# Mixers of the first layer: mask added by four products of 64 rows and 64 columns, with a new order of the mixers' work

**Trace summary.** One profiled execution on the slowest core, in us unless ns is written; L12 is line 12 of the kernel. 1 busy time (PEld: TensorE's weight loads), 2 busy tenths in 40 slices (PEclk: granted clock), 3 DMA queues, 4 the chain that ended last, 5 costly groups with the idle time before them and its releaser, 6 DMA issues. The chain is left out here.

```text
span 480.6 us, 9886 instructions; the slowest of 8 cores (475.2 to 480.6 us)
## 1 busy us (share of the span) xinstructions
PE 396.8 (83%) x3448; PEld 237.5 (49%) x3448; DVE 352.3 (73%) x1025; ACT 235.0 (49%) x474; POOL 206.2 (43%) x285
## 2 busy tenths in 40 slices
PE   3772867679999999999996998999979687896784
PEld 1431543233544544443444987888857532452243
DVE  5546765899898998988834499988886159974813
ACT  1157753659787866676674243343333110521241
POOL 4277845777175211312021399888886200001001
PEclk9855788899999999999999799999999988999998
DMA  6595436432423112303000821111101020011000
GB/s 139 143 223 155 127 112 193 113 101 74 140 81 87 52 39 58 93 9 89 2 24 1 221 75 44 46 45 53 57 25 57 11 66 2 1 34 33 2 1 11
DMA packets 46120, 34.14 MB, mean 71 GB/s; under 512 B 6316, under 2 KB 42078, under 8 KB 45944
## 3 DMA queue, kind: packets, MB, share of 16 engines
q1 hardware_dynamic: 44040, 32.63, 25.2%
q10 hardware_dynamic: 2032, 0.89, 0.7%
HBM read 21.62 MB, written 0.26 MB: 46 GB/s over the span
## 5 line engine op out<-in xcount | busy, mean ns | idle before, releaser
L1209 DVE CUSTOM_DVE_ANT_0 m_masked<-m_ring,m_maskq 128x256 bf16<-128x256 f32 x192 | 68.7, 420 | 5.2 <-PE m_ring L1360 4.6
L1082 ACT ACTIVATE m_E<-m_Sc 128x1024 f32<-128x1024 f32 x64 | 62.1, 1021 | 16.1 <-PE m_Sc L1394 15.9
L426 PE MATMUL c_L<-held_c_phi,xT 128*128 128x128 f32 x512 | 64.8, 282 | 0.9 <-PEq L803 0.9
L426 PEld LDWEIGHTS c_L<-held_c_phi,xT 128*128 128x128 f32 x512 | 63.4, 199 | 3.7 <-issue 1.3
L331 ACT ACTIVATE c_E<-c_L 128x1024 f32<-128x1024 f32 x32 | 32.8, 1024 | 53.1 <-PE c_L L437 51.1
L1026 ACT ACTIVATE m_W<-m_W,m_bs 128x128 f32<-128x128 f32 (+1 forms) x128 | 46.3, 445 | 8.8 <-POOL m_W L940 8.1
L368 DVE TENSOR_REDUCE c_M<-c_L 128x128 bf16<-128x1024 f32 x32 | 38.7, 1209 | 13.3 <-PE c_L L426 13.3
L299 POOL TENSOR_TENSOR c_half_sum<-c_E 128x512 f32<-128x512 f32 x32 | 40.5, 1266 | 13.2 <-ACT c_E L331 11.5
L940 POOL TENSOR_TENSOR m_W<-m_W,m_future 128x256 f32<-128x256 f32 x56 | 39.2, 736 | 12.2 <-DMA m_W<-gates_g_dram 12.2
L1394 PE MATMUL m_Sc<-m_maskk,held_identb 128*128 128x512 bf16 x128 | 38.7, 384 | 0.0
L1407 PE MATMUL m_ring<-m_E,m_bV 128*32 128x256 f32 x512 | 33.2, 384 | 0.4 <-DVE m_mx L1209 0.3
(11 more groups left out here) (304 smaller groups left out, 808.8 us busy)
## 6 DMA issues: line engine op xcount, KB each, us to landing
m_W<-gates_g_dram SPq DMA_DIRECT2D x28, 256.0 KB, 4.1
c_We<-in_c_W SPq DMA_DIRECT2D x16, 256.0 KB, 2.7
m_bq<-m_bparts SPq DMA_DIRECT2D x48, 64.0 KB
m_bk<-m_bparts SPq DMA_DIRECT2D x48, 64.0 KB
m_aq<-m_aparts SPq DMA_DIRECT2D x48, 32.0 KB, 2.3
m_ak<-m_aparts SPq DMA_DIRECT2D x48, 32.0 KB, 2.2
xT<-in_xT SPq DMA_DIRECT2D x4, 256.0 KB, 6.4
x_all<-in_x SPq DMA_DIRECT2D x1, 1024.0 KB, 12.7
```

The lines of the kernel that those rows point to most:

```text
L426: mm = pe.matmul(L[:, u % RING, b, :], xT[:, b, tt * P:(tt + 1) * P], phi[:, c * P:(c + 1) * P], start=b % 4 == 0, stop=True, skip_group_c ...
L1082: act.activation(E[:, (2 * g + kt) % 4, :, :], Sc[:, i, :].rearrange("p (j q) -> p j q", j=GJ), ACT.Exp, scale=SCALE).then_inc(pair_free[i ...
L1209: ins = dve.tensor_tensor_reduce(masked[:, at, c, :], src[:, c * S:(c + 1) * S], maskq[:, qt], 1.0, -3e38, ALU.add, ALU.max, mx[:, qt, col ...
```

**Timings so far.**

- time, median of 3 runs: 486.79 us (482.86, 486.79, 492.9)
- profiled execution: time, span of its slowest core: 482.4 us, 480.6 us (core 1)
- spans of the eight cores: 475.2 to 480.6 us
- PE busy: 396.8 us (83%)
- DVE busy: 352.3 us (73%)
- ACT busy: 235.0 us (49%)
- POOL busy: 206.2 us (43%)
- share of the 16 DMA engines, main queue: 25.2%

**Reference program.**

```python
q = (Q @ wq.T).reshape(N, Lq, H, HD).transpose(0, 2, 1, 3)
kk = (K @ wk.T).reshape(N, Lq, H, HD).transpose(0, 2, 1, 3)
v = (V @ wv.T).reshape(N, Lq, H, HD).transpose(0, 2, 1, 3)
score = jnp.einsum('bhqd,bhkd->bhqk', q, kk) / jnp.sqrt(jnp.float32(HD))
score = jnp.where(mask == 0, -jnp.inf, score)
weights = jax.nn.softmax(score, axis=-1)
attn = jnp.einsum('bhqk,bhkd->bhqd', weights, v)
```

**Change tried.** The identity products of 128 rows become products of 64 rows and 64 columns of the array: for each of the two banks, one product writes partitions 0 to 63 and one writes partitions 64 to 127. Bank i takes its operands from rows 64 i to 64 i + 63, so that both halves of the mask must lie in both halves of the partitions. Eight DMAs of SyncE (`g.halves`) make those copies, `halves_q` and `halves_k`, once; PE waits for them where it waited for DVE's masks. DVE builds the mask by keys once instead of twice. All places of the order, and so the uses of the PSUM banks and the order of the loads for the next stage (`g.phi`), are worked out anew. The number of sequences whose maxima PE masks stays 2.

```diff
@@ -613,43 +613,44 @@
 PLACES = {
-    "a.qk0": (0, 12, 39, 68, 101, 152, 187, 245,), "a.gates1": (1, 32, 63, 97, 202, 218, 278, 346,), "g.x0": (2,),
...
-    "a.causal0": (26, 45, 48, 61, 126, 141, 193, 241,), "g.first3": (27,),
...
-    "a.scale0": (36, 83, 109, 143, 156, 239, 313, 344,), "g.masks0": (37,),
...
-    "g.context0": (129,), "b.max0": (131, 180, 207, 283, 321, 378, 403, 437,),
...
+    "a.qk0": (0, 14, 39, 53, 105, 129, 175, 242,), "a.gates0": (1, 42, 91, 115, 179, 225, 269, 369,),
...
+    "b.max6": (138, 173, 245, 299, 347, 390, 426, 454,), "g.context0": (141,), "g.halves0": (142,),
...
@@ -713,7 +714,8 @@
         mask32 = held["mask"]
         maskq = sc.sb("maskq", [P, TT, S], BF16)
         masked = sc.sb("masked", [P, 4, 2, S], BF16)
-        maskk = sc.sb("maskk", [P, TT, 2, S], BF16)
+        maskk = sc.sb("maskk", [P, TT, S], BF16)
+        halves_q, halves_k = (sc.sb(f"halves_{n}", [P, 2, TT, S], BF16) for n in "qk")
         ctxT = sc.sb("ctxT", [P, B, S])
         bxT = sc.sb("bxT", [P, S])
         z, zu = sc.sb("z", [P, 2, S]), sc.sb("zu", [P, 2, S])
@@ -738,11 +740,11 @@
         a_stack_in = [sc.sem(f"a_stack_in{i}") for i in range(2)]
         b_stack_in = [sc.sem(f"b_stack_in{i}") for i in range(NB)]
         g_in = [sc.sem(f"g_in{i}") for i in range(NW)]
-        (cleared, ones_set, masks, ctx_in, chain, a_rest, b_rest, a_middle, b_middle, a_first, b_first, a_parts_done,
+        (cleared, ones_set, masks, halves_in, ctx_in, chain, a_rest, b_rest, a_middle, b_middle, a_first, b_first, a_parts_done,
          zeroed, b_zeroed, future_set, bs_done, arg_done, w_done, p_done, h_ve, h_rstd, h_done, opened, scaled, a_ve, a_rstd, a_x_done, b_parts_done,
          mrow, xres_done, b_ve, b_rstd, b_x_done, spare) = (
             sc.sem(n) for n in (
-            "cleared", "ones_set", "masks", "ctx_in", "chain", "a_rest", "b_rest", "a_middle", "b_middle", "a_first",
+            "cleared", "ones_set", "masks", "halves_in", "ctx_in", "chain", "a_rest", "b_rest", "a_middle", "b_middle", "a_first",
             "b_first", "a_parts_done", "zeroed", "b_zeroed", "future_set", "bs_done", "arg_done", "w_done", "p_done", "h_ve", "h_rstd", "h_done", "opened", "scaled",
             "a_ve", "a_rstd", "a_x_done", "b_parts_done", "mrow", "xres_done", "b_ve", "b_rstd",
             "b_x_done", "spare"))
@@ -817,6 +819,15 @@
 
                 def masks_of_b(b, n):
                     held.load(sp, "b")
+
+                def halves_of_masks(b, n):
+
+                    for at, (src, dst) in enumerate(((maskk, halves_k), (maskq, halves_q))):
+                        sp.wait_ge(masks, at + 1)
+                        for i in range(2):
+                            for j in range(2):
+                                sp.dma_start(dst[HALF * i:HALF * i + HALF, j], src[HALF * j:HALF * j + HALF])\
+                                    .then_inc(halves_in, 16)
 
                 def contexts(b, n):
                     sp.dma_start(ctxT[:], w["ctxT"].rearrange("b d n -> d b n")).then_inc(ctx_in, 16)
@@ -876,7 +887,7 @@
                         sp.dma_start(bq[b % NB][row:row + 1], nmT[PAIRS * half:PAIRS * half + PAIRS, :])\
                             .then_inc(mrow, 16)
 
-                walk({"a.gates": maxima_of_gates, "g.loads": masks_of_b, "g.context": contexts, "g.x": load_x, "g.phi": load_c,
+                walk({"a.gates": maxima_of_gates, "g.loads": masks_of_b, "g.halves": halves_of_masks, "g.context": contexts, "g.x": load_x, "g.phi": load_c,
                       "a.send": send_a, "b.send": send_b, "b.mrow": max_rows})
 
             @block.gpsimd
@@ -1107,9 +1118,9 @@
 
                 def masks_of_b(b, n):
                     held.wait(dve, "b")
-                    for dst, n in ((maskq[:], 0), (maskk[:, :, 0, :], 1), (maskk[:, :, 1, :], 1)):
-                        dve.tensor_scalar(dst, mask32[:, n], 0, -BIG, ALU.is_equal, ALU.mult).then_inc(masks, 1)
-                    dve.wait_ge(masks, 3)
+                    for dst, n in ((maskk, 1), (maskq, 0)):
+                        dve.tensor_scalar(dst[:], mask32[:, n], 0, -BIG, ALU.is_equal, ALU.mult).then_inc(masks, 1)
+                    dve.wait_ge(masks, 2)
 
                 def first_maxima(b, n):
 
@@ -1345,13 +1356,25 @@
                                        start=True, stop=True)
                     mm.then_inc(done, 1)
 
+                def add_mask(banks, halves):
+
+                    last = {}
+                    for j in range(2):
+                        for i, dst in enumerate(banks):
+                            rows = slice(HALF * i, HALF * i + HALF)
+                            last[i] = pe.matmul(dst[HALF * j:HALF * j + HALF], identb[rows, rows],
+                                                halves[rows, j, :].unsqueeze(1).broadcast_to([HALF, 2, S]),
+                                                start=False, stop=True, skip_group_check=True)
+                    return last
+
                 def maxima(b, n):
 
                     g, qt = n // TT, n % TT
                     q, k = bq[b % NB], bk[b % NB]
                     if n == 0:
                         pe.wait_ge(b_stack_in[b % NB], B_SENT * (b // NB + 1) + 32)
-                        pe.wait_ge(masks, 3)
+                    if b == 0:
+                        pe.wait_ge(halves_in, 16 * 8)
                     banks = [fill(pe, f"b.max{n}", b, f".{half}") for half in range(2)]
                     by_pe = b < MASKED_BY_PE
                     for c in range(2):
@@ -1362,9 +1385,10 @@
                                            skip_group_check=True)
                             if c and not by_pe:
                                 mm.then_inc(done, 1)
-                    for dst, done in banks if by_pe else []:
-                        pe.matmul(dst, identb[:, :], maskq[:, qt].unsqueeze(1).broadcast_to([P, 2, S]), start=False,
-                                  stop=True, skip_group_check=True).then_inc(done, 1)
+                    if by_pe:
+                        last = add_mask([dst for dst, done in banks], halves_q[:, :, qt])
+                        for half, (dst, done) in enumerate(banks):
+                            last[half].then_inc(done, 1)
 
                 def max_row(b, n):
 
@@ -1390,11 +1414,8 @@
                                 at = 512 * half + c * S
                                 pe.matmul(Sc[:, i, at:at + S], k[rows, 2 * g + c, kt * P:(kt + 1) * P],
                                           q[rows, 2 * g + c, :], start=c == 0, stop=False, skip_group_check=True)
-                        for half in range(2):
-                            mm = pe.matmul(Sc[:, i, 512 * half:512 * half + 512], identb[:, :],
-                                           maskk[:, kt].rearrange("p c q -> p (c q)"), start=False, stop=True,
-                                           skip_group_check=True)
-                        mm.then_inc(pair_full[i], 1)
+                        last = add_mask([Sc[:, i, 0:512], Sc[:, i, 512:1024]], halves_k[:, :, kt])
+                        last[1].then_inc(pair_full[i], 1)
 
                 def outputs_b(b, g):
 
```

**Estimate beforehand.** The prediction took PE to bound the mixers, DVE close behind; 6 to 8 us from the 140 us stretch and 2 to 3 us from the tail made about 10 us off 486.8, likeliest 476.5 us, range 467 to 486 us.

**Outcome.** The edit cost 2.1% of the run time.

| | changed | before |
|---|---|---|
| first comparison, median | 496.06 us (490.5 to 497.53, 4 runs) | 489.85 us (4 runs) |
| ratio, 95% interval | 1.0209 [1.0123, 1.0294] | |
| second comparison, median | 490.64 us (480.87 to 497.45, 10 runs) | 485.08 us (25 runs) |
| ratio, 95% interval | 1.0012 [0.9951, 1.0073] | |
| profiled execution, slowest core | 494.9 us (core 6) | 480.6 us (core 1) |

The account below looks back on a forecast made before the run.

Parts of the forecast that it names:

- Where the change acts: In the mixers, bound by PE from 100 to 240 us: PE busy for 134.3 of 140 us, DVE for 125.5.
- the size of the saving: Mask products on PE: a piece falls from 0.86 to 0.45 to 0.6 us, 20 to 32 us less PE work in all.
- The step that failed: Mixers: the 140 us stretch falls to 132 to 134 us, 6 to 8 us gained, and the tail gives 2 to 3 us.
- The tail from 240 to 262 us: End of the mixers, PE busy for 19.5 of 22 us and DVE for 9.2: 2 to 3 us gained.
- what limits the gain: DVE's work stays in the 140 us stretch, which therefore can't fall under 125.5 us.
- The copies, put at nothing: The eight copies of the mask were called small, with no time given for them.
- The new order, thought to move things either way: In the first 100 us, which wait for loads and chains, the new order moves them a few us either way.
- The path to the other side: New order delays early sequences or DVE, and quarter products do not overlap: about 492 us; slower by over 2% had chance 0.08.

**Why the prediction was wrong.**

It said 476.5 us, faster, by three steps: the mask products become 20 to 32 us cheaper on PE; about 10 us of that shorten the mixers, since PE bounds them; and the new order and the eight copies move the start by a few us either way, counted as nothing. Measured were medians of 496.06 us (ratio 1.0209 [1.0123, 1.0294]) and, with more executions, 490.64 us (ratio 1.0012 [0.9951, 1.0073]).

**Where the change acts was right, the size of the saving was not.** The four quarter products do run together: four that are listed with 0.40 us each pass in 0.34 us. But scores and mask still differ in form (64 by 128 and 64 by 64), and each change still costs about 0.1 us: 0.33 us for the scores, where 0.22 us is their time next to products of the same form, and 0.34 us for the mask. A piece went from 0.86 to 0.67 us, 0.2 us in place of the forecast 0.25 to 0.4; over 80 pieces that is 16 us in place of 20 to 32, and the two groups of mask products lost 14 to 15 us of listed time. PE's busy time between the first maxima and the next stage, in which products side by side count once, fell by 8 to 10 us. The Trainium skill, page "TensorEngine Tiling (Array Packing)", section "Key Properties", says that a change of tiling mode drains the engine; the trace agrees with it as far as time shows, with about 0.1 us more for the scores ahead of a product of another form.

**The step that failed is that a shorter PE shortens the mixers by about 10 us.** Between the first maxima and the next stage PE's busy time fell from 169.1 to 160.9 us and the stretch from 185.7 to 185.5 us (160.3 and 184.2 us in a second profile). Two effects are in that. With the quarter products in the old order, 8.0 us less of busy PE shortened the stretch by 2.2 us, not much more than the 1.3 us by which two profiles of one kernel differ; in the new order 9.5 to 10.1 us less shortened it by 4.5 to 5.8 us, but that order by itself, with the old mask products, had made it 4.3 us longer. The tail from 240 to 262 us, from which 2 to 3 us were expected, had PE busy for 19.8 us in place of 19.5. PE waits in many short steps of a fixed order, and the time it gave up became waiting: PE's waits in the stretch rose from 16.1 to 23.8 us (means of eight cores), those for DVE's maxima from 5.0 to 8.3 us, those for ACT from 4.0 to 9.9 us. Rows of each kernel, some of PE's longest waits in the stretch (before on core 4, then changed on core 4):

```profile
PE m_ring L1360 <- DVE m_mx L1209: 2.7, 4, 1.5
...
PE m_ring L1360 <- DVE mh_r L1161: 2.4, 1, 2.4
```

```profile
PE m_ring L1383 <- ACT m_aparts L1001: 5.1, 1, 5.1
PE m_ring L1383 <- DVE m_mx L1220: 3.1, 6, 0.7
```

The prediction named DVE, busy for 125 of 140 us, as what limits the gain. That was half right at most: with half of every maximum left out, which takes some 39 us of DVE's work away, the changed kernel's stretch fell to 180.7 us only, 3.5 to 4.8 us less, and PE then waited for ACT instead. Neither PE nor DVE alone holds the stretch. That the chain between the three engines in the given order does is what the waits suggest; no run took work off ACT.

**The copies, put at nothing, cost time in the queue that issues them.** The first maxima came at 79.2 us (78.4 in the second profile) in place of 75.3. The prediction called the eight copies small and named no price for them. What counts is the queue: SyncE issues almost without a pause from 45 to 82 us in the kernel before, at about 0.6 us each, and every send of the stacks stands in that line. With the quarter products in the old order the eight copies moved the next send from 51.2 to 56.1 us, PE's wait for it grew from 0.5 to 6.0 us, and the first maxima came at 80.2 us. With the same bytes in sixteen copies the wait was 11.0 us and the first maxima came at 85.4 us. Issued by ACT, they held ACT for 5 us, and PE waited 4.5 us for it. In the changed kernel the copies are not what delays the first maxima, since the new order with neither copies nor quarter products has them at 78.4 us too; they show later, where SyncE's line is still full at 87 us: ACT waits 9.1 us for a send that SyncE issues at 86.6 us (core 4), and PE in turn 5.1 us for ACT:

```profile
86.63 0.59 SPq L612 DMA_DIRECT2D m_ak<-m_aparts  x1
```

```profile
89.86 0.38 ACT L1000 ACTIVATE m_az<-m_ring 128x256 f32<-128x256 f32 x1 [9.15 <-DMA m_ak<-m_aparts]
```

**The new order, thought to move things either way, is the larger loss.** Alone, with the old mask products, it costs 3.1 us at the start and 4.3 us in the stretch, so that the next stage starts at 268.4 us in place of 261.1 (ratio 1.0216 [1.0116, 1.0317]). The quarter products with their copies alone, in the old order, cost 4.9 us at the start and give back 2.2 us: 263.8 us (ratio 1.0107 [1.0040, 1.0174]). With both the next stage starts at 264.7 and 262.6 us: later than before, earlier than with the new order alone, and not told apart from the quarter products alone. The cheap mask is worth 4.5 to 5.8 us of the stretch in the order made for it, which does not pay for that order.

**So the main cause of the missing gain:** 14 to 15 us of mask products less on PE are worth only 2.2 us of the stretch in the old order and 4.5 to 5.8 us in the new one, since PE waits for DVE and ACT in their place, and each of the two things that came with them costs as much or more: the new order 7.3 us to the start of the next stage (one profile of each kernel, means of eight cores), the eight DMA issues in a full SyncE queue 4.9 us at the start in the old order. Together the next stage began 1.5 to 3.6 us later than before, 0.3 to 0.7% of the time. In the profile of the first comparison the rest is the granted clock of 0.81 behind the mixers on four cores, which cost core 6 9.7 us in the stage of 512 products and 5.5 us behind it against core 4, which kept 1.00; it does not come with every execution of the changed kernel, whose ratio was 1.0012 in the larger comparison, and why it comes stays open. Why the new order is slower by itself stays open too: no part of it was put back alone.

The path to the other side that the prediction gave (a bad order, and quarter products that do not overlap, 492 us) was half there: the order did cost 7.3 us to the start of the next stage, but the products did overlap. That 490.64 us comes near its 492 us is luck, as one of its two conditions was not met.

**What to carry to other kernels.**

Before a change that adds small transfers, look at the issuing queue and not at the bytes: a queue without gaps passes on every issue, about 0.6 us each here, to all that stands behind it, and an engine that issues in its place is held as long. When an engine is busy for 95% of a stretch but in a fixed order with two others at 75 to 90%, price a saving on it by the waits that will replace it (here 8 to 10 us less of busy PE gave 2.2 to 5.8 us); a run with work of the second engine left out tells how far that goes. Measure a new order and the change that it serves apart from each other: here the order alone cost 7.3 us, more than the change gained in it, and that could not be seen in the kernel that had both.

**What the runs showed of the hardware.**

- In one execution cores 0, 1, 6 and 7 had a granted clock of 0.81 from about 260 us on, and cores 2, 3, 4 and 5 had 1.00 at the same time. The Trainium skill, page "TensorE: Matmul & The Clock Gate", section "Part 1: The HAM clock gate", tells of a limiter of 13/16 (0.8125) that takes a whole die once three of its cores run dense products. The figure agrees with the trace.
- A masked maximum on DVE (128 x 256) is listed with 0.42 us and its read of the accumulator with 0.08 us, but in a row of them each starts 0.345 us after the one ahead (196.54 to 200.33 us for eleven). A sum of listed durations would have put the cost of 192 of them at 97 us; at the pace it is 66 us.
- An issue of a DMA held SyncE's queue for about 0.62 us (four took 2.43 and 2.51 us) and ACT's for as long (three took 1.93 us, four 2.58 us) with 64 KB in 64 rows; with half the bytes eight took 4.99 and 5.72 us.
